# Turning the rows of a routed feed-forward three blocks ahead, into four pairs of half buffers

## The chip, the cores and the metric

The kernel runs on one core of one Trainium2 chip. The metric is the device time of one execution in microseconds; runs are compared by their median. One execution was also taken by the hardware profiler, and all rows of the trace come from that one.

## The reference

128 sequences of 128 tokens pass through one layer of a small language model: a token embedding, attention under a sparse causal mask, and a feed-forward part in which each row goes through two of eight experts. The change touches the feed-forward part alone:

```python
topk_val, topk_idx = jax.lax.top_k(logits, TOP_K)          # TOP_K = 2 of 8 experts
weights = jax.nn.softmax(topk_val, axis=-1)
...
h = jnp.einsum('btd,efd->btef', x, fc1_w) + fc1_b          # d = 128, f = 512
h1, h2 = jnp.split(h, 2, axis=-1)
a = jax.nn.silu(h1) * h2
y = jnp.einsum('bteh,edh->bted', a, fc2_w) + fc2_b
out = jnp.einsum('bted,bte->btd', y, cw)
```

The layer's output is its input plus `out`, for 16384 rows of 128 numbers.

## The kernel before

The kernel computes only the two chosen experts of each row. The rows are sorted by expert through DRAM: a list `xs[k]` for each choice k, in which each expert's rows stand together, cut into blocks of 256 rows (`BLK`). There are two passes (`TOPK`): blocks 0 to 71 serve the first choice, blocks 72 to 142 the second (`LAST` is 142), 143 blocks in all. A loop turn is 8 blocks (`XBUFS`); j is the block's place in its turn, and z = j % 2. Each row carries its normed input, the sum so far, its two gate weights and the places where it goes next.

Each engine runs the blocks in its own fixed order, and semaphores tie them together. For block n:

- SP (`load_rows`, L431 to L435) loads the 256 rows into buffer `xt[j]`, after the writes of the block that used this buffer 8 blocks before have landed (`added[j]`). The buffers are the attention part's `v` and `kT`, by which names they appear in the trace.
- TensorE (`block_of`, L1422 to L1437) waits for the low half of tile n, for the weights and for the gate of block n−1, and runs fc1 side 0 (six matmuls of L1235 to L1237), then fc1 side 1 (six more), then fc2 of block n−1 (`fc2`, L1409 to L1420: a matmul for the bias at L1414 and eight rows of L1418). Ahead of fc2 it waits for `actT` of block n−1 and for the earlier use of the accumulator. Last come the two transposes (`rows_in`, L1390 to L1397, the matmuls at L1396) that turn the rows of block n+2 into a tile of PSUM, one of the two banks in `XB`.
- ACT (`block_of`, L714 to L725) takes the silu of side 0 (L720) when fc1 side 0 has signalled, copies biases and low weight parts for block n+3 (L711, L712), and copies the turned tile of block n+2 to its high half, `x3_hi` (`halve`, L701 to L705).
- DVE (`turn`, L1167 to L1183) makes `actT` from side 1 and the silu (L1143, two instructions), casts the high weight parts of block n+3 (`high_part`, L1165), multiplies the result of fc2 of block n−1 by the gate weight and adds it to the rows (`give`, L1133, two instructions), and subtracts the high half from the turned tile, which gives the low half `x3_lo` (`rest`, L1124 to L1127). fc1 works with both halves in three products.
- POOL (`write_rows`, L661 to L668) waits for `give` and writes the block's rows back with two indirect DMAs (L666): in pass 0 to the second list, in pass 1 to the output.

So the high and low halves of two tiles exist at a time, and a tile is turned two blocks before it is used:

```python
x3_hi = [xT_hi[0][:, 0:BLK], xT_hi[1][:, 0:BLK]]; x3_lo = [xT_lo[0][:, 0:BLK], xT_lo[1][:, 0:BLK]]
...
            def halve(n, z):
                act.wait_ge(x3T_full, LEAD + n + 1)
                act.wait_ge(h2_full, LEAD + n - 1)
```

At the start of each pass tiles 0 and 1 are turned ahead of the loop. DVE and TensorE have the first and the last turn of a pass written out and the turns between them as a hardware loop; ACT has only the last turn written out.

Of the kernel before, what the change touches and what calls it, by code (L numbers as in the profile page):

```python
# [23 lines left out]
GB = 4  # L24
OB = 2 * GB
BLK = 256
PART = D + 2
ROW = 2 * PART
TOKEN, BASE, TARGET = D + 1, PART, ROW - 1
# [7 lines left out]
XBUFS = 8  # L37
WBUFS = 4
MASKED = -1.0e38
EPS = 1e-5  # L40
LEAD = 64
# [112 lines left out]
def build(nc, a, out, codes_dram, xs, spare, nseq):  # L154
# [7 lines left out]
    PH = NT // BLK + EXPERTS  # L162
    R = NT + BLK
    PR = EXPERTS * (R + BLK)
    LAST = TOPK * PH - 2
    TRASH = LISTS + EXPERTS
    ctx = ExitStack()
    with ctx:
# [49 lines left out]
        def scratch(room, parts, cols, dt=F32):  # L218
# [70 lines left out]
        pad_rows = sb("pad_rows", [S, 2, 2, ROW])  # L289
        xt = [t[:].rearrange("p a b -> p (a b)")[:, m * 2 * ROW:(m + 1) * 2 * ROW].rearrange("p (r c) -> p r c", r=2)  # L290
              for t in (*v, kT[0]) for m in range(GB * HEADS * HD // (2 * ROW))][0:XBUFS]
        x3_hi = [xT_hi[0][:, 0:BLK], xT_hi[1][:, 0:BLK]]; x3_lo = [xT_lo[0][:, 0:BLK], xT_lo[1][:, 0:BLK]]
        gate = [masked[1][:, 4 * i:4 * i + 4].rearrange("p (a b) s -> p a (b s)", a=2) for i in range(2)]
        actT = [probsT[:, 4 * i:4 * i + 4].rearrange("p (a b) s -> p a (b s)", a=2) for i in range(2)]

# [383 lines left out]
        def _(act):  # L679
# [18 lines left out]
                act.sem_inc(s, LEAD)  # L698
            act.wait_ge(s_zero, 1)

            def halve(n, z):  # L701

                act.wait_ge(x3T_full, LEAD + n + 1)
                act.wait_ge(h2_full, LEAD + n - 1)
                nc.scalar.copy(x3_hi[z], ps[:, XB[z], 0:BLK]).then_inc(x3hi_ready, 1)  # L705

            def weights(n, j, e):

                act.wait_ge(actT_ready, LEAD + 2 * (n - WBUFS + 1))
                carry_wait(act)  # L710
                nc.scalar.copy(b1_now[j % WBUFS][:], b1_all[:, bass.ds(e * 4, 4)])  # L711
                nc.scalar.copy(w1_now[j % WBUFS][:, FC1:W1ROW], w1_parts[:, bass.ds(e, 1), FC1:W1ROW].bitcast(F32).rearrange("p a c -> p (a c)")).then_inc(low_ready, 1)  # L712

            def block_of(n, j, experts, last=False, ahead=True):  # L714

                z = j % 2
                act.wait_ge(h1_full, LEAD + n + 1)
                act.wait_ge(actT_ready, LEAD + 2 * (n - 1))
                for f in range(2):
                    nc.scalar.activation(gate[z][:, f], ps[:, H1[z], f * BLK:(f + 1) * BLK], ACT.Silu,  # L720
                                         bias=b1_now[j % WBUFS][:, f:f + 1]).then_inc(gate_ready, 1)
                if ahead:
                    weights(n + WBUFS - 1, (j + WBUFS - 1) % XBUFS, (experts >> (3 * j)) & (EXPERTS - 1))
                if not last:
                    halve(n + 2, z)  # L725

            def step(o, st, opening=False):
                kind, i = st[0], st[1]
# [90 lines left out]
            for k in range(TOPK):  # L819
                for n in range(2):  # L820
                    halve(k * PH + n, n)
                with act.Fori(k * PH // XBUFS, (k + 1) * PH // XBUFS - 1) as i:
                    experts = experts_of(i)
                    for j in range(XBUFS):
                        block_of(XBUFS * i + j, j, experts)
                if k == 0:
                    act.wait_ge(experts_ready, LEAD + TOPK)
                experts = experts_of((k + 1) * PH // XBUFS - 1)
                for n in range((k + 1) * PH - XBUFS, min((k + 1) * PH, LAST + 1)):
                    block_of(n, n % XBUFS, experts, last=(n + 2 > (PH - 1, LAST)[k]), ahead=(n + WBUFS - 1 <= LAST))  # L830


        @block.vector
        def _(dve):
# [286 lines left out]
                link_table(V.tensor_reduce(tab_p1[:, ms], tab_p[:, ms], AX, ALU.add))  # L1121
                V.tensor_copy(table_p[:, ms], tab_p1[:, ms]).then_inc(experts_ready, 1)

            def rest(n, z):  # L1124

                dve.wait_ge(x3hi_ready, LEAD + n + 1)
                V.tensor_tensor(x3_lo[z], ps[:, XB[z], 0:BLK], x3_hi[z].bitcast(F32), ALU.subtract).then_inc(x3lo_ready, 1)  # L1127

            def give(k, i, j):

# [36 lines left out]
            def turn(k, i, before, first=False, last=False):  # L1167

                if last and k == 0:
                    dve.wait_ge(experts_ready, LEAD + TOPK)  # L1170
                experts = dve.value_load(table_p[0:1, bass.ds(i, 1)], min_val=0, max_val=EXPERTS ** XBUFS - 1)
                ends = last and k == TOPK - 1
                for j in range(XBUFS - 1 if ends else XBUFS):
                    n = XBUFS * i + j
                    block_of(n, j)
                    if not ends or n + WBUFS - 1 <= LAST:
                        high_part(j + WBUFS - 1, (experts >> (3 * j)) & (EXPERTS - 1))
                    if j > 0:
                        give(k, i, j - 1)
                    elif not first:  # L1180
                        give(k, before, XBUFS - 1)
                    if not last or n + 2 <= (PH - 1, LAST)[k]:
                        rest(n + 2, j % 2)  # L1183

            dve.wait_ge(s_w1hi, EXPERTS)
            dve.wait_ge(experts_ready, LEAD + 1)
# [13 lines left out]
        def _(pe):  # L1200
# [198 lines left out]
            def fc1(i, j, side):  # L1399

                z, bank, full = j % 2, (H1, H2)[side], (h1_full, h2_full)[side]
                for f in range(2):
                    cols = slice(side * HID + f * 128, side * HID + (f + 1) * 128)
                    lows = slice(FC1 + side * HID + f * 128, FC1 + side * HID + (f + 1) * 128)
                    ins = three(ps[:, bank[z], f * BLK:(f + 1) * BLK], w1_now[j % WBUFS][:, cols], w1_now[j % WBUFS][:, lows],
                                x3_hi[z], x3_lo[z])
                ins.then_inc(full, 1)

            def fc2(n, j, e):  # L1409
# [12 lines left out]
            def block_of(i, j, first=False, last=False):  # L1422

                n, z = XBUFS * i + j, j % 2
                pe.wait_ge(x3lo_ready, LEAD + n + 1)
                pe.wait_ge(low_ready, LEAD + n + 1)
                pe.wait_ge(high_ready, LEAD + n + 1)
                pe.wait_ge(gate_ready, LEAD + 2 * (n - 1))
                fc1(i, j, 0)
                if not first:  # L1430
                    e = pe.value_load(table_e[0:1, bass.ds(n - 1, 1)], min_val=0, max_val=EXPERTS - 1)
                pe.wait_ge(actT_ready, LEAD + 2 * (n - 1))
                fc1(i, j, 1)
                if not first:
                    fc2(n - 1, (j - 1) % XBUFS, e)
                if not last:
                    rows_in(n + 2, i + (j + 2) // XBUFS, (j + 2) % XBUFS)  # L1437

            for st in first_steps():
                if st == ("key", 0, 0):  # L1440
# [15 lines left out]
            for k in range(TOPK):  # L1456
                pe.wait_ge(table_ready, LEAD + k + 1)
                for n in range(2):
                    rows_in(k * PH + n, k * turns, n)
                for j in range(XBUFS):  # L1460
                    block_of(k * turns, j, first=(j == 0))
                with pe.Fori(k * turns + 1, (k + 1) * turns - 1) as i:
                    for j in range(XBUFS):
                        block_of(i, j)
                for n in range((k + 1) * PH - XBUFS, min((k + 1) * PH, LAST + 1)):
                    block_of((k + 1) * turns - 1, n % XBUFS, last=(n + 2 > (PH - 1, LAST)[k]))
                e = pe.value_load(table_e[0:1, n:n + 1], min_val=0, max_val=EXPERTS - 1)
                fc2(n, n % XBUFS, e)

# [34 lines left out]
```

## Time and profile before

| what | value |
|---|---|
| median of three runs | 1410.54 us (1408.59 to 1410.61) |
| the profiled execution | 1404.5 us, of which the span of instructions is 1402.7 us |
| busy in the span: TensorE, DVE, ACT, POOL | 1204.7, 991.4, 982.6, 753.3 us |
| the feed-forward blocks | about 865 to 1390 us of the span |
| TensorE's idle time ahead of L1235, whole span | 92.8 us |

The busy shares are means over the whole span. The attention part, up to about 865 us, keeps TensorE and ACT busy nearly throughout; in the feed-forward part TensorE shows 70 to 80%, DVE 50 to 60%, ACT 40%, POOL 50%. What the feed-forward part waits for is read from that part alone. Matmul rows overlap: the end of a row is modelled, and a group of rows can end later than the next one starts.

### The profile page before, as it was taken

What the parts mean: (1) busy time and instruction counts of PE and PEld (TensorE: products, weight loads), DVE (VectorE), ACT (ScalarE), POOL (GpSimd) and SP (SyncE); (2) the same over time, 40 slices, a digit from 0 to 9 for tenths busy, and PEclk for the clock granted to TensorE, in tenths of its full rate; (3) what the DMA queues carried; (4) which work ended last, traced back from release to release, by engine and by line L of the source; (5) the groups of instructions that cost most, each with busy time, mean ns of one, the idle gap of its engine ahead of it and who ended that gap; (6) DMA issues with size and microseconds to landing.
All of it is one profiled execution on the core that took longest, in us unless ns stands there. A gap on an engine that the chain in (4) does not pass through costs nothing. (4 is left out here: it accounts for less than half of the span.)

```text
span 1402.7 us, 45360 instructions
## 1 busy us (share of the span) xinstructions
PE 1204.7 (86%) x13125; PEld 1037.3 (74%) x13126; DVE 991.4 (71%) x3799; ACT 982.6 (70%) x3491; POOL 753.3 (54%) x1082
## 2 busy tenths in 40 slices
PE   6899999999999999999999963877787768778774
PEld 4578888878888887888888753777777767777774
DVE  6569888888888888888888766655555545555553
ACT  3799999999999999999999853544444434444442
POOL 6336655555555555555555443555555535555554
PEclk9999999999999999999999996999999989999998
DMA  5240110101010010101001113454444333333331
GB/s 159 77 181 20 42 36 29 46 29 42 29 41 33 31 43 29 42 30 40 33 32 42 43 43 100 140 152 151 146 146 146 121 126 107 110 113 113 105 111 50
DMA packets 68049, 108.97 MB, mean 78 GB/s; under 512 B 12756, under 2 KB 32948, under 8 KB 67860
## 3 DMA queue, kind: packets, MB, share of 16 engines
q1 hardware_dynamic: 50068, 62.67, 15.5%
q0 software_dynamic: 17920, 45.55, 9.0%
q8 instruction: 31, 0.51, 0.1%
q14 instruction: 30, 0.25, 0.1%
HBM read 45.66 MB, written 54.11 MB: 71 GB/s over the span
## 5 line engine op out<-in xcount | busy, mean ns | idle before, releaser
L764 ACT ACTIVATE probs<-ps,neg_max 128x128 f32<-128x128 f32 (+1 forms) x1024 | 337.5, 361 | 10.1 <-DVE neg_max L961 10.0
L1235 PE MATMUL ps<-xT_hi,w_now 128*128 128x256 f32 x572 | 178.7, 312 | 92.8 <-DVE xT_lo L1127 90.3
L705 ACT CAST xT_hi<-ps 128x256 fp32r<-128x256 f32 x143 | 54.3, 379 | 256.8 <-PE ps L1396 226.2
L764 ACT ACTIVATION_READ_ACCUMULATOR probs<-ps,neg_max 128x1 f32 x1024 | 234.1, 229 | 0.0
L574 POOL TENSOR_TENSOR probs<-probs,inv_sums 128x384 f32<-128x384 f32 x120 | 98.8, 823 | 220.6 <-DVE inv_sums L910 220.6
L1235 PEld LDWEIGHTS ps<-xT_hi,w_now 128*128 128x128 f32 x572 | 109.7, 192 | 109.5 <-DVE xT_lo L1127 97.0
L1237 PE MATMUL ps<-xT_hi,w_now 128*128 128x256 f32 x572 | 162.6, 284 | 0.0
L1236 PE MATMUL ps<-xT_lo,w_now 128*128 128x256 f32 x572 | 162.3, 284 | 0.0
L666 POOL DMA_INDIRECT xs<-v x108 | 104.0, 963 | 105.3 <-DVE v L1133 76.0
L631 POOL DMA_INDIRECT xs<-normed,row x128 | 136.7, 1068 | 40.2 <-issue 36.8
L1133 DVE SCALAR_TENSOR_TENSOR v<-ps,v 128x128 f32<-128x128 f32 x216 | 65.7, 347 | 130.9 <-PE ps L1418 122.5
L666 POOL DMA_INDIRECT out_h<-v x108 | 104.1, 964 | 99.0 <-DVE v L1133 70.3
L1143 DVE SCALAR_TENSOR_TENSOR probsT<-ps,b_now,masked 128x256 f32<-128x256 f32 x286 | 124.8, 479 | 42.2 <-PE ps L1237 16.5
L1418 PE MATMUL ps<-w,probsT 128*128 x1144 | 152.3, 276 | 0.0
L1376 PEld LDWEIGHTS ps<-w_o,mixedT 128*128 128x128 f32 x1024 | 136.0, 190 | 9.7 <-issue 2.3
L1363 PEld LDWEIGHTS ps<-probsT,v 128*64 128x64 f32 x2048 | 109.3, 136 | 45.0 <-issue 43.9
L1376 PE MATMUL ps<-w_o,mixedT 128*128 128x136 f32 x1024 | 140.5, 280 | 1.4 <-ACT mixedT L792 1.2
L1418 PEld LDWEIGHTS ps<-w,probsT 128*128 128x128 f32 x1144 | 140.6, 192 | 0.1
L1363 PE MATMUL ps<-probsT,v 128*64 128x128 f32 x2048 | 140.1, 279 | 0.1
L720 ACT ACTIVATE masked<-ps,b_now 128x256 f32<-128x256 f32 x286 | 120.4, 475 | 27.0 <-PE ps L1237 15.9
L773 ACT ACTIVATE probsT<-ps,rstd_now 128x512 f32<-128x512 f32 x128 | 88.2, 689 | 61.7 <-PE ps L1345 41.6
L1328 PEld LDWEIGHTS ps<-kT,qT 64*64 64x64 f32 x4096 | 99.3, 133 | 36.6 <-issue 36.6
(243 smaller groups left out, 3239.4 us busy)
## 6 DMA issues: line engine op xcount, KB each, us to landing
v<-xs SPq DMA_DIRECT2D x108, 260.0 KB
kT<-xs SPq DMA_DIRECT2D x35, 260.0 KB
xs<-pad_rows SPq DMA_DIRECT2D x16, 520.0 KB, 3.0
normed<-h SPq DMA_DIRECT2D x32, 256.0 KB
w_parts<-in_w SPq DMA_DIRECT2D x1, 2048.0 KB, 8.8
xs<-normed,row POOLq DMA_INDIRECT x128
xs<-v POOLq DMA_INDIRECT x108
out_h<-v POOLq DMA_INDIRECT x108
```

The lines of the kernel that those rows point to most:

```text
L631: pool.indirect_dma_start(xs[0], bass.IndirectOffsetOnAxis(ap=row[par][:, j:j + 1].bitcast(U32), axis=0), normed2[par][:, j], None).then_i ...
L666: pool.indirect_dma_start((xs[1], out)[k], bass.IndirectOffsetOnAxis(ap=xt[j][:, r, GOES_TO[k]:GOES_TO[k] + 1].bitcast(U32), axis=0), xt[j ...
L720: nc.scalar.activation(gate[z][:, f], ps[:, H1[z], f * BLK:(f + 1) * BLK], ACT.Silu, bias=b1_now[j % WBUFS][:, f:f + 1]).then_inc(gate_rea ...
L764: ins = nc.scalar.activation(probs_p[par][:, half, slots[n]], ps[:, SCORES + half, slots[n]], ACT.Exp, bias=neg_max[par][:, half, n:n + 1] ...
L1143: V.scalar_tensor_tensor(actT[z][:, f], ps[:, H2[z], f * BLK:(f + 1) * BLK], b1_now[j % WBUFS][:, 2 + f:3 + f], gate[z][:, f], ALU.add, AL ...
L1235: T.matmul(dst, w_hi_, x_hi_, start=True, stop=False)
L1236: T.matmul(dst, w_hi_, x_lo_, start=False, stop=False)
L1237: return T.matmul(dst, w_lo_, x_hi_, start=False, stop=True)
L1328: ins = T.matmul(ps[c * HQ:(c + 1) * HQ, SCORES + e, slots[n]], qT[gp][rows, pair, at + high * HQ:at + high * HQ + HQ], kT[gp][rows, pair, ...
L1363: ins = T.matmul(ps[e * HD:(e + 1) * HD, MIX, pair * S:(pair + 1) * S], v[gp][:, j, head * HD:(head + 1) * HD], probsT[:, e * PAIRS + pair ...
L1376: ins = T.matmul(ps[:, QUERY, 0:D2], mixedT[:, n], w_o[:, n], start=(n == 0), stop=(n == PAIRS - 1))
L1418: ins = T.matmul(ps[:, YB[z], r * D:(r + 1) * D], actT[z][:, half, r * S:(r + 1) * S], w2[:, bass.ds(e * 2 * D + half * D, D)], start=Fals ...
```

## The change

A tile is turned three blocks before its use instead of two. The buffers `xT_hi` and `xT_lo`, 512 columns each, are cut into halves of 256, so that there are four pairs of high and low halves instead of two. At the start of a pass tiles 0 and 1 are turned as before; behind its first block TensorE turns tiles 2 and 3, and from then on each block n turns tile n+3. ACT and DVE copy and subtract in the same order. Since the first block differs, ACT's first turn of each pass is now written out, and its loop begins one turn later. The bank of PSUM still alternates by the tile's parity, and TensorE still waits for the low half of the tile that used the bank before.

```diff
+AHEAD = 3
-        x3_hi = [xT_hi[0][:, 0:BLK], xT_hi[1][:, 0:BLK]]; x3_lo = [xT_lo[0][:, 0:BLK], xT_lo[1][:, 0:BLK]]
+        x3_hi = [t[:, m * BLK:(m + 1) * BLK] for t in xT_hi for m in range(2)]; x3_lo = [t[:, m * BLK:(m + 1) * BLK] for t in xT_lo for m in range(2)]
...
-            def halve(n, z):
+            def halve(n, j):
                 act.wait_ge(x3T_full, LEAD + n + 1)
-                act.wait_ge(h2_full, LEAD + n - 1)
-                nc.scalar.copy(x3_hi[z], ps[:, XB[z], 0:BLK]).then_inc(x3hi_ready, 1)
+                act.wait_ge(h2_full, LEAD + n + 1 - len(x3_hi))
+                nc.scalar.copy(x3_hi[j % len(x3_hi)], ps[:, XB[j % 2], 0:BLK]).then_inc(x3hi_ready, 1)
...
+                if first:
+                    halve(n + 2, j + 2)
                 if not last:
-                    halve(n + 2, z)
+                    halve(n + AHEAD, j + AHEAD)
...
-                with act.Fori(k * PH // XBUFS, (k + 1) * PH // XBUFS - 1) as i:
+                experts = experts_of(k * PH // XBUFS)
+                for j in range(XBUFS):
+                    block_of(k * PH + j, j, experts, first=(j == 0))
+                with act.Fori(k * PH // XBUFS + 1, (k + 1) * PH // XBUFS - 1) as i:
...
-            def rest(n, z):
+            def rest(n, j):
+                m = j % len(x3_hi)
                 dve.wait_ge(x3hi_ready, LEAD + n + 1)
-                V.tensor_tensor(x3_lo[z], ps[:, XB[z], 0:BLK], x3_hi[z].bitcast(F32), ALU.subtract).then_inc(x3lo_ready, 1)
+                V.tensor_tensor(x3_lo[m], ps[:, XB[j % 2], 0:BLK], x3_hi[m].bitcast(F32), ALU.subtract).then_inc(x3lo_ready, 1)
...
-                    if not last or n + 2 <= (PH - 1, LAST)[k]:
-                        rest(n + 2, j % 2)
+                    if first and j == 0:
+                        rest(n + 2, j + 2)
+                    if not last or n + AHEAD <= (PH - 1, LAST)[k]:
+                        rest(n + AHEAD, j + AHEAD)
...
-                                x3_hi[z], x3_lo[z])
+                                x3_hi[j % len(x3_hi)], x3_lo[j % len(x3_hi)])
...
+                if first:
+                    rows_in(n + 2, i, j + 2)
                 if not last:
-                    rows_in(n + 2, i + (j + 2) // XBUFS, (j + 2) % XBUFS)
+                    rows_in(n + AHEAD, i + (j + AHEAD) // XBUFS, (j + AHEAD) % XBUFS)
```

The conditions for the last blocks of a pass change from n + 2 to n + AHEAD in the same way.

## Rows read from the trace of the kernel before

**Rows 1.** Table by stage, second pass: us, busy (x) of PE, PEld, DVE, ACT, POOL, PEclk, DMA share, GB/s.
```profile
1136.00:1388.00 252.00, 200.93 (x1623) 190.97 (x1623) 144.31 (x420) 120.00 (x349) 131.09 (x136) 0.99 0.36 107
```

**Rows 2.** Groups by line, 866 to 1388 us: count, busy, mean ns, idle before and releasers.
```profile
L1235 PE MATMUL ps<-xT_hi,w_now 128*128 128x256 f32 x571 | 178.1, 312 | 92.0 <-DVE xT_lo L1127 89.5 <-issue 2.4
...
L1414 PE MATMUL ps<-b_parts,add_parts 128*128 x143 | 42.3, 296 | 13.0 <-DVE probsT L1143 12.0 <-issue 0.8
...
L705 ACT CAST xT_hi<-ps 128x256 fp32r<-128x256 f32 x141 | 53.5, 380 | 251.5 <-PE ps L1396 221.0 <-remote 26.6 <-issue 4.0
```

**Rows 3.** Timeline of POOL in a steady cycle: start, us, instruction, idle before.
```profile
1313.25 0.96 POOL L666 DMA_INDIRECT out_h<-kT  x1 [2.50 <-DVE kT L1133]
...
1317.04 0.96 POOL L666 DMA_INDIRECT out_h<-v  x1 [0.30 <-issue]
1320.49 0.96 POOL L666 DMA_INDIRECT out_h<-v  x1 [2.49 <-DVE v L1133]
```

**Rows 4.** Timeline of TensorE in the same cycle: fc2(121), fc1(124), fc2(123).
```profile
1314.51 1.05 PE L1418 MATMUL ps<-w,probsT 128*128 x8
...
1320.07 0.39 PE L1235 MATMUL ps<-xT_hi,w_now 128*128 128x256 f32 x1 [1.65 <-DVE xT_lo L1127]
...
1321.76 1.06 PE L1418 MATMUL ps<-w,probsT 128*128 x8
```

**Rows 5.** Timelines of DVE and ACT in the same cycle, from their wake-up.
```profile
1319.08 0.61 DVE L1133 SCALAR_TENSOR_TENSOR v<-ps,v 128x128 f32<-128x128 f32 x2 [3.17 <-PE ps L1418]
1319.60 0.41 DVE L1127 TENSOR_TENSOR xT_lo<-ps,xT_hi 128x256 fp32r<-128x256 f32 x1
1319.93 0.87 DVE L1143 SCALAR_TENSOR_TENSOR probsT<-ps,b_now,masked 128x256 f32<-128x256 f32 x2
...
1321.05 0.61 DVE L1133 SCALAR_TENSOR_TENSOR v<-ps,v 128x128 f32<-128x128 f32 x2
...
1321.95 0.88 DVE L1143 SCALAR_TENSOR_TENSOR probsT<-ps,b_now,masked 128x256 f32<-128x256 f32 x2
...
1319.12 0.37 ACT L705 CAST xT_hi<-ps 128x256 fp32r<-128x256 f32 x1 [3.84 <-PE ps L1396]
```

**Rows 6.** Timelines around two other bursts of POOL in the first pass.
```profile
872.85 0.95 POOL L666 DMA_INDIRECT xs<-v  x1 [15.56 <-DVE v L1133]
...
874.55 0.28 PE L1237 MATMUL ps<-xT_hi,w_now 128*128 128x256 f32 x1
...
875.72 0.84 ACT L720 ACTIVATE masked<-ps,b_now 128x256 f32<-128x256 f32 x2 [1.18 <-PE ps L1237]
...
1091.93 0.96 POOL L666 DMA_INDIRECT xs<-v  x1 [3.51 <-DVE v L1133]
...
1093.24 0.41 PE L1237 MATMUL ps<-xT_hi,w_now 128*128 128x256 f32 x1
...
1093.69 0.84 ACT L720 ACTIVATE masked<-ps,b_now 128x256 f32<-128x256 f32 x2 [0.91 <-PE ps L1237]
```

**Rows 7.** Timeline of TensorE: an fc2 that begins after a wait for actT.
```profile
1204.61 0.38 PE L1414 MATMUL ps<-b_parts,add_parts 128*128 x1 [2.26 <-DVE probsT L1143]
...
1204.82 1.08 PE L1418 MATMUL ps<-w,probsT 128*128 x8
```

**Rows 8.** Timeline of SP: load 128 is the first of these five.
```profile
1320.01 14.93 SPq L435 DMA_DIRECT2D v<-xs  x5
```

**Rows 9.** The page's DMA issues: a store of twice the size, us to landing.
```profile
xs<-pad_rows SPq DMA_DIRECT2D x16, 520.0 KB, 3.0
```

**Rows 10.** Timeline of TensorE: first matmuls of blocks 58 and 66, 108 and 113.
```profile
1071.60 0.36 PE L1235 MATMUL ps<-xT_hi,w_now 128*128 128x256 f32 x1
...
1101.48 0.36 PE L1235 MATMUL ps<-xT_hi,w_now 128*128 128x256 f32 x1
...
1262.95 0.39 PE L1235 MATMUL ps<-xT_hi,w_now 128*128 128x256 f32 x1 [1.69 <-DVE xT_lo L1127]
...
1279.42 0.36 PE L1235 MATMUL ps<-xT_hi,w_now 128*128 128x256 f32 x1
```

More of the change, by code:

```diff
@@ L712, in weights, with block_of @@
                 nc.scalar.copy(w1_now[j % WBUFS][:, FC1:W1ROW], w1_parts[:, bass.ds(e, 1), FC1:W1ROW].bitcast(F32).rearrange("p a c -> p (a c)")).then_inc(low_ready, 1)
-            def block_of(n, j, experts, last=False, ahead=True):
+            def block_of(n, j, experts, first=False, last=False, ahead=True):
                 z = j % 2
@@ L829, in _ @@
                 for n in range((k + 1) * PH - XBUFS, min((k + 1) * PH, LAST + 1)):
-                    block_of(n, n % XBUFS, experts, last=(n + 2 > (PH - 1, LAST)[k]), ahead=(n + WBUFS - 1 <= LAST))
+                    block_of(n, n % XBUFS, experts, last=(n + AHEAD > (PH - 1, LAST)[k]), ahead=(n + WBUFS - 1 <= LAST))
         @block.vector
@@ L1465, in _ @@
                 for n in range((k + 1) * PH - XBUFS, min((k + 1) * PH, LAST + 1)):
-                    block_of((k + 1) * turns - 1, n % XBUFS, last=(n + 2 > (PH - 1, LAST)[k]))
+                    block_of((k + 1) * turns - 1, n % XBUFS, last=(n + AHEAD > (PH - 1, LAST)[k]))
                 e = pe.value_load(table_e[0:1, n:n + 1], min_val=0, max_val=EXPERTS - 1)
```

## The prediction

> **What bounds the kernel now.** Only the feed-forward part is touched, so I first read the table by stage for its second pass [rows 1]. 136 writes of POOL, two a block, make 68 blocks in 252.0 us: 3.71 us a block. TensorE runs at 0.99 of its clock, the 2.4 GHz level, and TensorE's busy time, 200.9 of 252.0 or 2.95 a block, is the largest of all and yet not the stretch. Next I read the groups by line for both passes [rows 2]: TensorE's one large idle time is 92.0 us, nearly all of it before fc1's first matmul (L1235), released by DVE's low half (L1127). That is the wait which turning one block earlier would take away; in front of fc2 (L1414) it idles 13.0 us. But the third row warns: ACT's copy of a turned tile (L705) waits 251.5 us, 221.0 of them for TensorE's transposes. The transposes are late or are seen late.
>
> The timeline tells which. POOL issues its four writes of two blocks without a break from 1313.25 to 1318.00, then waits 2.49 for DVE and starts again at 1320.49 [rows 3]: a cycle of 7.24 us for two blocks, 3.62 each, close to the stage's mean. TensorE's fc2(121) ended by its row at 1314.51 + 1.05 = 1315.56 [rows 4]. Yet DVE's two `give` instructions for it start at 1319.08, after a wait put down to that fc2, and ACT copies the tile at 1319.12, after 3.84 of waiting for the transposes [rows 5]. Both wake within 0.04 us of each other, 1.08 after POOL's last write ended (1318.00), and 3.5 after fc2. So I read: while POOL issues a burst of writes, the semaphores of TensorE's results don't get out; they come together when the burst is over. I call this the hold. From the release DVE needs 1320.49 − 1319.08 = 1.41 until POOL starts the next burst: `give` 0.61, then 0.80 for the signal. The cycle closes: burst 4.75, release 1.08, `give` and signal 1.41, together 7.24. TensorE's wait of 1.65 before 1320.07 is inside it, not its cause: it waits for the tile whose copy ACT could only start at the release.
>
> The hold has an edge. At 872.85 and 1091.93 POOL starts bursts [rows 6]. In the second, side 0 of fc1 ends at 1093.24 + 0.41 = 1093.65, 1.72 after the burst's start, and ACT wakes at 1093.69: the signal got out. In the first it ends at 874.83, 1.98 after the start, and ACT wakes at 875.72, 0.89 late. In the steady cycle fc2(123) ends at 1322.82, 2.33 after 1320.49, and its `give` comes only with the next release.
>
> **The change, part by part.** Each block still has two transposes, one copy on ACT and one subtraction on DVE; they serve tile n+3 instead of n+2, at the same place in each engine's order. Steady cost of instructions: 0.
>
> (a) TensorE's wait at L1235. At the release, ACT and DVE now prepare a tile one block further on, so fc1(124) no longer waits for what starts at 1319.12. TensorE runs fc1(124) inside the hold and then meets fc2(123), which needs `actT`(123). DVE makes that at 1319.93 + 0.87 = 1320.80 [rows 5], since fc1(123)'s signals were held too. So TensorE waits at L1414 instead. When an fc2 begins after such a wait, its rows run from 1204.61 to 1204.82 + 1.08 = 1205.90, 1.29 us [rows 7]. From 1320.80 plus 0.13 for the start (my estimate from the wait that ended there) fc2(123) runs until 1322.22, 0.60 sooner than the 1322.82 of before. If its signal is held all the same, the next release still begins 1.08 after POOL's last write, with the same two `give`s to do: 0 us gained. Behind L1414 in TensorE's queue stand only the transposes of tile 127; ACT and DVE would wait for those until the release anyway.
>
> What gain, then, is hidden? At best all 92.0 us; at least 0; less than 0 if an earlier signal breaks the rhythm (rivals). I take 0, because 1.73 after the burst's start (1322.22 − 1320.49) lies between the signal that got out at 1.72 and the one that was late at 1.98, and because `give`(123) lies behind `actT`(124), which ends at 1321.95 + 0.88 = 1322.83 [rows 5].
>
> (b) The loads. Each tile is wanted a block, 3.62 us, sooner. Row load 128 is issued at 1320.01 [rows 8], once its buffer's earlier writes have landed. The nearest row with a landing time is a store of twice the size, 520 KB, with 3.0 us [rows 9], so I estimate landing by 1323.0; the transposes of tile 128, one block behind 1322.2, come at about 1324.9. Margin some 1.9 us: cost 0; if a landing were 1 us past the margin in every second block it would be at most 71 us, which nothing in the trace suggests. SP's queue holds the same loads in the same order, and POOL's the same writes.
>
> (c) Copying into the four halves: same shapes, same durations, 0. ACT's copy in block n waited for side 1 of fc1 of block n itself and now waits for that of block n−1, which is older: 0, and no later start is possible from it.
>
> (d) The start of each pass: one tile's transposes, copy and subtraction (about 0.4 us on each engine, as the copy and the subtraction of [rows 5]) are moved forward, not added, and fc1 of block 0 does not wait for them. 0, bounds −0.4 to +0.4 each.
>
> (e) ACT's first turn is written out: more code, no more instructions. No row shows what code costs to bring in. The nearest is eight blocks that took 29.88 instead of 28.96 [rows 10], for whatever reason; so at most 0.9 for each of two written-out turns, +1.8, and at least 0, or a little less than 0 as one loop turn falls away. I take 0: ACT idles much of each cycle.
>
> Sum: 0. The profiled execution takes 1404.5 us, a span of 1402.7 and 1.8 around it. The median of the runs is 1410.54, 6.0 above, and I predict on that scale: 1410.5 us.
>
> One rule bears on the reading of (a). The Trainium skill, page "Perfetto Trace Analysis", section "Summary: the profiler window per engine type", says that a TensorE row closes at an estimated end and that semaphore propagation is hidden from the profile. The trace agrees that a row's end isn't its signal: 1315.56 against 1319.08. Were row ends signals, the sum would be −92; by arrivals it is 0.
>
> **The rivals.**
> *Slower: the signal of fc2(123) gets out early.* Then `give`(123) follows `actT`(124) at about 1322.8, before POOL has finished, and POOL goes on with a third block: six writes, five spacings of 1.26 and one of 0.96, 7.28 us. Now DVE's next instruction is the subtraction for tile 127, whose transposes ended some 2.1 after the burst's start and are held. `give`(124) stands behind it. At that release ACT's copy, the subtraction, `actT`(125), the weight cast and then `give` follow one another. In the old cycle [rows 5] the subtraction starts 1319.60 − 1319.12 = 0.48 after the copy did, and from it to the end of the second `give`, 1321.05 + 0.61 = 1321.66, it is 2.06; with 0.8 for the signal that makes 3.4 instead of 1.41. Three blocks take 7.28 + 1.08 + 3.4 = 11.76 against 10.86, and the cycle behind it is the old one: +0.9 per five blocks. Over 143 blocks that is +26; where only half the cycles fall in, +13. For it: one stretch of eight blocks of before took 1101.48 − 1071.60 = 29.88, against 28.96 in the steady cycle [rows 10]. It decides from the point where fc2 ends under about 1.75 after the burst's start.
>
> *Faster: the transposes' signal gets out too.* Then DVE isn't stuck, the six writes are followed by the usual 2.49, and three blocks take 9.77, 3.26 each: −1.1 per three, −52 if always, −13 to −26 in a quarter to a half of the cycles. For it: five blocks of before took 1279.42 − 1262.95 = 16.47, 3.29 each [rows 10]. Against it: those transposes stand behind fc2, later than the edge.
>
> *The change does what its wait says:* TensorE's 92.0 us simply go, to about 1318. Against it stands the common release of ACT and DVE.
>
> **How the numbers follow.** About 0.2%, 2.8 us, is what a measurement of this kernel can tell from no change. Forecast (period unchanged, wait moved): 0.37, of it 0.25 within 0.2% and 0.06 on either side; its own range is 1404 to 1417. Slower rival 0.32; faster rival 0.27; the wait simply gone 0.04. So faster 0.37, same 0.25, slower 0.38. The range runs from −26 to +22, 1384 to 1432: it leaves out the wait gone, the faster rival beyond half of the cycles and the slower one in nearly all, together some 0.2.
>
> **What would show it.** Right: L1235's idle time falls from 92 to under 20 us, a similar sum appears at L1414 from `probsT` L1143, POOL's bursts stay at four writes and 7.24 us apart, ACT's and DVE's wake-ups still stand about 1.1 after each burst. Slower rival: bursts of six, then over 3 us of DVE waiting through L1127 before the next. Faster: bursts of six with 2.49 behind them. Wrong altogether: wake-ups in the middle of bursts, or TensorE waiting at L1396 for row loads.

## The result and the profile after

The changed kernel takes 1424.26 us (median of 10 runs, 1416.96 to 1428.50) against 1408.43 us for the kernel before (10 runs beside it): a ratio of 1.0105, 95% interval 1.0084 to 1.0125. It is slower by about 15 us. The profiled execution took 1425.6 us, a span of 1423.9. That is 21.2 more than before, so the two profiled executions lie further apart than the medians; 18.5 of it stand between POOL's first and last write of a block.

The table by stage of the changed kernel, for its two passes (columns as in [rows 1]):

```profile
868.00:1135.00 267.00, 223.45 (x1649) 215.44 (x1649) 147.60 (x426) 124.02 (x358) 135.74 (x140) 0.90 0.45 137
1146.00:1408.00 262.00, 217.62 (x1612) 211.14 (x1611) 143.82 (x416) 121.25 (x347) 131.31 (x136) 0.89 0.34 103
```

136 writes of the second pass now take 262 us, 3.85 a block instead of 3.71 [rows 1]. TensorE's granted clock went from 0.97 in the first pass and 0.99 in the second to 0.90 and 0.89, and its busy time grew with that, though it runs the same matmuls.

The groups by line of the changed kernel, 868 to 1408 us (L1244 is fc1's first matmul, L1423 fc2's first, L706 ACT's copy of a turned tile, L667 POOL's writes):

```profile
L1244 PE MATMUL ps<-xT_hi,w_now 128*128 128x256 f32 x571 | 184.4, 323 | 3.0 <-issue 2.9
...
L667 POOL DMA_INDIRECT xs<-v x108 | 104.5, 968 | 103.8 <-DVE v L1140 75.3 <-issue 28.2 <-DVE kT L1140 0.3
L667 POOL DMA_INDIRECT out_h<-v x104 | 100.2, 964 | 100.1 <-DVE v L1140 72.9 <-issue 27.2
...
L706 ACT CAST xT_hi<-ps 128x256 fp32r<-128x256 f32 x141 | 53.2, 377 | 178.2 <-PE ps L1405 116.6 <-remote 53.7 <-issue 7.4
L1423 PE MATMUL ps<-b_parts,add_parts 128*128 x141 | 47.7, 338 | 74.7 <-DVE probsT L1150 73.9 <-issue 0.9
...
L667 POOL DMA_INDIRECT xs<-kT x36 | 35.1, 974 | 38.8 <-DVE kT L1140 30.0 <-issue 8.8
L667 POOL DMA_INDIRECT out_h<-kT x32 | 31.1, 972 | 33.6 <-DVE kT L1140 26.1 <-issue 6.9 <-DVE v L1140 0.6
```

TensorE's wait ahead of fc1 is gone, 92.0 to 3.0 us [rows 2], and most of it stands ahead of fc2 now, 13.0 to 74.7. POOL's idle time ahead of its writes is 103.8 + 100.1 + 38.8 + 33.6 = 276.3 us in these four groups; the same four groups of before had 105.3 + 97.7 + 30.2 + 26.5 = 259.7. The 16.6 us between them are most of the 18.5 that the stage lost in these two profiles. That alone names no cause, since any loss in this stage would show as idle time of POOL; what fills the longer gaps has to be read.

Where POOL waits longer is seen in one cycle of the second pass. POOL's timeline, then TensorE's (fc2(78), the transposes of tile 82, fc1(80) with the last matmul of its side 0, fc2(79)), then DVE's (`give`(78), the subtraction for tile 82, `actT`(80), `give`(79)) and ACT's (the copy of tile 82, the silu of block 80):

```profile
1169.50 0.96 POOL L667 DMA_INDIRECT out_h<-v  x1 [2.44 <-DVE v L1140]
...
1175.84 0.96 POOL L667 DMA_INDIRECT out_h<-kT  x1 [0.30 <-issue]
1180.98 0.96 POOL L667 DMA_INDIRECT out_h<-kT  x1 [4.18 <-DVE kT L1140]
...
1188.25 0.96 POOL L667 DMA_INDIRECT out_h<-v  x1 [2.52 <-DVE v L1140]
```

```profile
1170.02 0.38 PE L1423 MATMUL ps<-b_parts,add_parts 128*128 x1 [0.88 <-DVE probsT L1150]
1170.23 1.07 PE L1427 MATMUL ps<-w,probsT 128*128 x8
1171.14 0.38 PE L1405 MATMUL ps<-ident,v 128*128 128x128 f32 x2
...
1171.96 0.28 PE L1246 MATMUL ps<-xT_hi,w_now 128*128 128x256 f32 x1
...
1179.55 0.58 PE L1423 MATMUL ps<-b_parts,add_parts 128*128 x1 [3.94 <-DVE probsT L1150]
1179.92 1.91 PE L1427 MATMUL ps<-w,probsT 128*128 x8
```

```profile
1172.09 0.61 DVE L1140 SCALAR_TENSOR_TENSOR kT<-ps,kT 128x128 f32<-128x128 f32 x2
1172.61 0.42 DVE L1134 TENSOR_TENSOR xT_lo<-ps,xT_hi 128x256 fp32r<-128x256 f32 x1
1178.44 0.88 DVE L1150 SCALAR_TENSOR_TENSOR probsT<-ps,b_now,masked 128x256 f32<-128x256 f32 x2 [5.42 <-ACT masked L721]
1179.23 0.42 DVE L1172 CAST w_now<-w_parts 128x512 fp32r x1
1179.56 0.61 DVE L1140 SCALAR_TENSOR_TENSOR kT<-ps,kT 128x128 f32<-128x128 f32 x2
```

```profile
1171.58 0.37 ACT L706 CAST xT_hi<-ps 128x256 fp32r<-128x256 f32 x1
1177.52 0.84 ACT L721 ACTIVATE masked<-ps,b_now 128x256 f32<-128x256 f32 x2 [5.57 <-remote]
```

POOL starts at 1169.50 and writes without a break until 1176.80: six writes. fc2(78) ends at 1170.23 + 1.07 = 1171.30, 1.80 behind the burst's start, and its signal gets out: `give`(78) follows at 1172.09, as soon as DVE is free, and POOL takes that block too. The transposes, ending 2.02 behind the start, get out as well. Side 0 of fc1(80) ends at 1171.96 + 0.28 = 1172.24, 2.74 behind the start, and is held: ACT wakes at 1177.52, 0.72 after the burst. Now `give`(79), for which fc2 was done long ago, stands on DVE behind `actT`(80), and that behind ACT's silu. `give` starts 2.04 after the release, POOL 1.42 later. The gap is 4.18 us where 2.49 was the rule [rows 3].

Counted from POOL's timeline (a burst is a run of writes less than 0.9 us apart; the few bursts of other lengths are not listed, and gaps between the passes are left out):

| kernel | bursts | of two / four / six | median gap behind a six / a four | sum of all gaps, us |
|---|---|---|---|---|
| before | 72 | 4 / 61 / 2 | 3.51 (one value) / 2.47 | 166.5 |
| changed | 66 | 3 / 44 / 15 | 4.37 / 2.50 | 183.5 |

The gaps grew by 17.0 us. A burst of six with its gap takes 7.28 + 4.37 = 11.65 us for three blocks; the old cycle makes three in 10.86. Three bursts of four have a gap of some 3.7 as well, by the same order on DVE. Fifteen times 0.79 and three times 1.2 are some 15 us, about the whole loss.

The order on DVE decides the gap. In the changed kernel, 23 gaps behind bursts of four and six have DVE wake from its wait at `give`, and none of them is longer than 2.61 us; 19 have it wake at `actT`, 16 of them longer than 2.9, with a median of 4.15.

### The profile page after: what moved, and what is told of

It is laid out like the page before. It is cut to its first block and busy times, and to the rows that moved or that the text cites. A ratio compares the mean times of both kernels' runs of the same rounds, so it can differ in the third digit from the quotient of the medians.

```text
span 1423.9 us, 45248 instructions
## 1 busy us (share of the span) xinstructions
PE 1244.6 (87%) x13125; PEld 1080.6 (76%) x13126; DVE 994.4 (70%) x3799; ACT 986.5 (69%) x3491; POOL 756.3 (53%) x1082
## 5 line engine op out<-in xcount | busy, mean ns | idle before, releaser
L1244 PE MATMUL ps<-xT_hi,w_now 128*128 128x256 f32 x572 | 184.9, 323 | 3.9 <-issue 2.9
L706 ACT CAST xT_hi<-ps 128x256 fp32r<-128x256 f32 x143 | 53.9, 377 | 183.3 <-PE ps L1405 121.7
L1246 PE MATMUL ps<-xT_hi,w_now 128*128 128x256 f32 x572 | 171.0, 299 | 5.2 <-issue 5.0
L1245 PE MATMUL ps<-xT_lo,w_now 128*128 128x256 f32 x572 | 171.5, 300 | 2.6 <-issue 2.6
L1427 PE MATMUL ps<-w,probsT 128*128 x1144 | 168.8, 296 | 0.0
L667 POOL DMA_INDIRECT xs<-v x108 | 104.5, 968 | 103.8 <-DVE v L1140 75.3
L667 POOL DMA_INDIRECT out_h<-v x108 | 104.0, 963 | 103.2 <-DVE v L1140 75.1
L1427 PEld LDWEIGHTS ps<-w,probsT 128*128 128x128 f32 x1144 | 156.7, 211 | 0.1
L1337 PE MATMUL ps<-kT,qT 64*64 64x128 f32 (+1 forms) x4096 | 115.9, 250 | 11.0 <-ACT probs L767 9.1
L966 DVE TENSOR_REDUCE neg_max<-ps 128x4 f32<-128x512 f32 x128 | 88.5, 691 | 51.4 <-PE ps L1342 51.2
```

Source lines behind the costliest of these rows:

```text
L667: pool.indirect_dma_start((xs[1], out)[k], bass.IndirectOffsetOnAxis(ap=xt[j][:, r, GOES_TO[k]:GOES_TO[k] + 1].bitcast(U32), axis=0), xt[j ...
L1244: T.matmul(dst, w_hi_, x_hi_, start=True, stop=False)
L1245: T.matmul(dst, w_hi_, x_lo_, start=False, stop=False)
L1246: return T.matmul(dst, w_lo_, x_hi_, start=False, stop=True)
L1337: ins = T.matmul(ps[c * HQ:(c + 1) * HQ, SCORES + e, slots[n]], qT[gp][rows, pair, at + high * HQ:at + high * HQ + HQ], kT[gp][rows, pair, ...
L1427: ins = T.matmul(ps[:, YB[z], r * D:(r + 1) * D], actT[z][:, half, r * S:(r + 1) * S], w2[:, bass.ds(e * 2 * D + half * D, D)], start=Fals ...
```

## The experiments

The theory is that of the slower rival, as the trace corrects it: fc2's signal gets out before the hold, POOL's burst grows to six writes, and at its end DVE has to make `actT`, with ACT's silu ahead of it, before it can give. Three others were kept: that the written-out turn or the buffers cost the time, that TensorE's own time or its low clock does, and that the late wake-ups have nothing to do with POOL's writes.

**1. All but the turning ahead.**

```diff
-AHEAD = 3
+AHEAD = 2
...
-                if first:
-                    halve(n + 2, j + 2)
...
-                if first:
-                    rows_in(n + 2, i, j + 2)
```

> The changed kernel with everything but the turning ahead: four pairs of half buffers and ACT's first turn written out stay, a tile is again turned two blocks ahead. Burst theory (the time is lost because fc2 now signals early, POOL's bursts grow to six writes, and at their end DVE has to make actT before it can give): bursts of four writes as before, at most 2 of six, TensorE's wait back at fc1, 1404 to 1413 us. Code theory (the written-out turn or the four buffers cost the time): stays at 1419 to 1428. Clock theory (the time is lost because TensorE falls to 1.2 GHz behind its longer waits): as burst theory, 1404 to 1413.

Measured: 1409.60 us, ratio to before 0.9993 (0.9983 to 1.0003). Of 71 bursts 61 are of four and 2 of six, and in its groups by line the wait is back ahead of fc1:

```profile
L1240 PE MATMUL ps<-xT_hi,w_now 128*128 128x256 f32 x572 | 179.7, 314 | 90.3 <-DVE xT_lo L1132 89.7 <-issue 0.5
```

The four pairs of halves and the written-out turn cost nothing that can be measured. The 15 us come from turning three ahead.

**2. fc2 later, by six matmuls.**

```diff
+                for m in range(6):
+                    T.matmul(ps[:, YB[z], 0:D], actT[z][:, m % 2, 0:S], w2[:, bass.ds(e * 2 * D, D)], start=True, stop=True, skip_group_check=True)
                 T.matmul(ps[:, YB[z], 0:2 * D], add_parts[:], b2_parts[:, bass.ds(e, 1)].broadcast_to([128, 2, D]), start=True, stop=False,
                          skip_group_check=True)
```

> The changed kernel with six more matmuls of 128 columns ahead of each fc2, behind its wait for actT, into the accumulator that fc2 then clears: some 0.7 us of TensorE work more per block, 100 us in all, and fc2's end from 1.73 to about 2.4 us behind the start of POOL's burst. Burst theory: fc2's signal is held again, bursts of six go down from 15 to at most 4, and the kernel gets faster by the work added: 1404 to 1416 us. Rival (TensorE's own time sets the end, the low clock included): slower than the 1424 of the changed kernel by 20 to 100 us, 1445 to 1525.

Measured: 1463.31 us, ratio 1.0377 (1.0360 to 1.0395). The expectation of the burst theory was missed, and the time lies in the range of its rival. TensorE's timeline says why (L1424 is the added line, twelve rows for six matmuls):

```profile
1001.78 1.50 PE L1424 MATMUL ps<-w,probsT 128*128 x12
1003.04 0.36 PE L1425 MATMUL ps<-b_parts,add_parts 128*128 x1
...
1005.77 1.50 PE L1424 MATMUL ps<-w,probsT 128*128 x12
```

The six take 1003.04 − 1001.78 = 1.26 us, not 0.7, a block takes 1005.77 − 1001.78 = 3.99, and TensorE doesn't wait in between: here it is the bound, and 130 of 138 bursts have two writes. So the run shows only that the dose was too large; it says nothing of what bounds the changed kernel.

**3. The same, by three matmuls.** The edit is `range(3)` in place of `range(6)`.

> The changed kernel with three extra matmuls ahead of each fc2 instead of six. The run with six showed 1.26 us for them from the first to the next line's start, so that TensorE's own work of 4.0 us a block set the period; three are 0.63 us, TensorE 3.3 us a block, under the 3.62 of POOL's cycle, and fc2's end goes from 1.73 to about 2.36 us behind the start of a burst. Burst theory: held again, bursts of six from 15 down to at most 5, faster than the changed kernel by work added: 1406 to 1418 us. Rival (TensorE's own time sets the end in the changed kernel): 1424 plus 90 us of work, or at least 1440.

Measured: 1417.36 us (six runs, 1412.35 to 1426.30), ratio 1.0060 (1.0027 to 1.0094). Bursts of six fell from 15 to 3, and a kernel with 0.63 us of TensorE work more in each block, 90 us in all, was not slower but by the medians 7 us faster than the changed kernel, though the intervals of the two overlap. That speaks against TensorE's own time as the cause. It is the upper end of what the burst theory gave: 12 bursts of two and 7 gaps of some 3.7 us behind bursts of four, with DVE at `actT` first, came instead, so the delay only half restores the old rhythm. The profiled execution was one of its slower ones, 1423.24 us, and its gaps sum to 182.8 us, hardly less than in the changed kernel: fewer bursts of six alone don't bring the time back.

**4. TensorE's work cut in the kernel before.** Two of fc1's three products are left out.

```diff
-                    ins = three(ps[:, bank[z], f * BLK:(f + 1) * BLK], w1_now[j % WBUFS][:, cols], w1_now[j % WBUFS][:, lows],
-                                x3_hi[z], x3_lo[z])
+                    ins = T.matmul(ps[:, bank[z], f * BLK:(f + 1) * BLK], w1_now[j % WBUFS][:, cols], x3_hi[z], start=True, stop=True)
```

> The kernel before with one of fc1's three products (the other two, with the low halves, are left out): some 0.95 us of TensorE work less per block, 135 us in all; nothing is turned further ahead. Burst theory: POOL's cycle doesn't get shorter than 7.24 us by that; fc2 now ends about 1.7 us behind a burst's start, as in the changed kernel, and bursts of six appear, 8 to 25 of them, with gaps of 3.4 to 4.6 us behind them: 1405 to 1435 us, not faster than before. TensorE theory (its work or its wait bounds the stage): 1290 to 1370 us.

Measured: 1407.76 us, ratio 0.9973 (0.9958 to 0.9988): 4 us for some 135 us of matmuls taken away. Its table by stage, and POOL's timeline in the second pass:

```profile
868.00:1120.00 252.00, 172.47 (x1037) 154.33 (x1036) 143.92 (x413) 120.70 (x344) 131.69 (x136) 0.84 0.47 141
```

```profile
1200.87 0.96 POOL L666 DMA_INDIRECT out_h<-v  x1 [4.27 <-DVE v L1133]
...
1207.20 0.96 POOL L666 DMA_INDIRECT out_h<-v  x1 [0.31 <-issue]
1212.58 0.96 POOL L666 DMA_INDIRECT out_h<-v  x1 [4.42 <-DVE v L1133]
```

So TensorE's work is not what bounds the kernel before. And an fc2 that ends earlier brings the bursts of six without any turning ahead: 30 of 58, more than the 8 to 25 expected, with a median gap of 4.05 us behind them. Six writes and 4.05 us are 11.33 us for three blocks, worse than the old cycle, but six bursts with a gap of 1.3 to 2.9 us stand among them and nearly even it out: all gaps sum to 171.5 us, 5.0 more than before. The expected "not faster than before" was missed by a little. The granted clock is 0.84 here, lower than in the changed kernel, and the time is not above that of before: a low clock need not cost time where TensorE isn't the bound.

**5. `give` ahead of the cast, in the changed kernel.** DVE's `give` and `high_part` change places in every block.

```diff
-                    if not ends or n + WBUFS - 1 <= LAST:
-                        high_part(j + WBUFS - 1, (experts >> (3 * j)) & (EXPERTS - 1))
                     if j > 0:
                         give(k, i, j - 1)
                     elif not first:
                         give(k, before, XBUFS - 1)
+                    if not ends or n + WBUFS - 1 <= LAST:
+                        high_part(j + WBUFS - 1, (experts >> (3 * j)) & (EXPERTS - 1))
```

> The changed kernel with DVE's give ahead of its cast of the next weights (0.33 us from start to start) in every block. Burst theory: the gap behind a burst of six is the chain silu, actT, cast, give, signal; without the cast it goes from about 4.4 to 4.1 us, the gap behind the usual burst of four stays at 2.5; 15 to 18 such gaps, 5 to 6 us less: 1417 to 1421 us against the changed kernel's 1424. Clock theory: the gaps don't matter, no change, 1422 to 1427.

Measured: 1422.07 us (four runs), ratio 1.0076 (1.0050 to 1.0102). DVE's and POOL's timelines at the end of a burst of six:

```profile
1205.54 0.88 DVE L1150 SCALAR_TENSOR_TENSOR probsT<-ps,b_now,masked 128x256 f32<-128x256 f32 x2 [5.10 <-remote]
1206.34 0.60 DVE L1140 SCALAR_TENSOR_TENSOR kT<-ps,kT 128x128 f32<-128x128 f32 x2
```

```profile
1207.75 0.96 POOL L667 DMA_INDIRECT out_h<-kT  x1 [3.71 <-DVE kT L1140]
```

`give` now follows `actT` directly: from the start of `actT` to POOL's write it is 2.21 us, where it was 1180.98 − 1178.44 = 2.54 in the burst shown of the changed kernel. The median gap behind a six went from 4.37 to 3.85. In the sum of gaps that is 178.0 against 183.5 us. The time moved the way the theory said, by 2 us at the medians instead of 5 to 6, and the intervals of the two kernels overlap: 18 bursts of six and nine long gaps behind fours instead of 15 and three took part of it back. The gap's make-up is shown; a gain in the time is not.

**6. Each half of a block handed to POOL by itself, in the kernel before.**

```diff
-                pool.wait_ge(y_ready, LEAD + XBUFS * i + j + 1)
-                carry_wait(pool)
                 for r in range(2):
+                    pool.wait_ge(y_ready, LEAD + 2 * XBUFS * i + 2 * j + r + 1)
+                    carry_wait(pool)
...
-                ins.then_inc(y_ready, 1)
+                    ins.then_inc(y_ready, 1)
...
-                pe.wait_ge(y_ready, LEAD + n - 1)
+                pe.wait_ge(y_ready, LEAD + 2 * (n - 1))
```

> The kernel before, with DVE's two give instructions signalling one by one, so that POOL writes a block's first half while DVE makes the second. Burst theory: the chain from the release to POOL's next start is the path, and it gets shorter by one give, 0.26 to 0.30 us for each of 71 bursts: 18 to 21 us less, 1388 to 1394 us, cycles of 6.95 instead of 7.24 us; less gain, or none, where fc2 then ends nearer to the burst's start and bursts of six appear (up to 1410). Rival (TensorE's wait for the tile bounds the stage): within 3 us of before, 1407 to 1413.

Measured: 1398.92 us, ratio 0.9932 (0.9911 to 0.9952). POOL's timeline in the second pass:

```profile
1315.89 1.01 POOL L666 DMA_INDIRECT out_h<-v  x1 [2.04 <-DVE v L1133]
...
1318.48 1.16 POOL L666 DMA_INDIRECT out_h<-v  x1 [0.30 <-issue]
1319.94 0.96 POOL L666 DMA_INDIRECT out_h<-v  x1 [0.30 <-issue]
1322.90 1.01 POOL L666 DMA_INDIRECT out_h<-v  x1 [2.00 <-DVE v L1133]
...
1329.91 1.01 POOL L666 DMA_INDIRECT out_h<-v  x1 [2.00 <-DVE v L1133]
```

The gap shrank from 2.49 to 2.00 here (median 2.08 behind a four), but the four writes take 5.01 instead of 4.75 (the first 1.01 and the third 1.16; why was not tried), so the cycle is 7.01 us instead of 7.24. TensorE's wait ahead of fc1 is still 88.9 us. The path from the release to POOL's next write sets the period, as the theory has it; TensorE's wait does not. This kernel is 10 us faster than the one before at the medians, where 18 to 21 were expected.

**7. The same in the changed kernel with `give` ahead of the cast.**

> The changed kernel with give ahead of the cast (1422 us by itself) and give signalling each half. Burst theory: 0.26 to 0.30 us less behind each of 64 bursts, 17 to 19 us: 1403 to 1407 us; gaps behind a burst of six from 3.9 to 3.6, behind one of four from 2.5 to 2.2. Rival: no change, 1419 to 1425.

Measured: 1425.14 us (four runs), ratio 1.0103 (1.0068 to 1.0138): a miss. Bursts of six went down to 9, but 31 of 53 bursts of four now have a gap of about 3.09 us behind them, DVE at `actT` first, so the shorter hand-over was given back. POOL's gaps sum to 186.0 us. This is the order on DVE again. In the profiles of the two kernels and of experiments 1 and 3 to 7 together, none of the 287 gaps in which DVE wakes at `give` is longer than 2.62 us, and 116 of the 125 in which it wakes at `actT` are longer than 2.9.

**8. Smaller writes in the second pass of the kernel before.**

```diff
-                                            bass.IndirectOffsetOnAxis(ap=xt[j][:, r, GOES_TO[k]:GOES_TO[k] + 1].bitcast(U32), axis=0),
+                                            bass.IndirectOffsetOnAxis(ap=xt[j][0:(S, 64)[k], r, GOES_TO[k]:GOES_TO[k] + 1].bitcast(U32), axis=0),
```

The rows that are written are cut to 64 partitions in the same way, so half of the second pass's output rows are left out.

> The kernel before, with the writes of the second pass covering 64 of 128 partitions: half of the second pass's rows of the output are left out, everything else stays, and the first pass is the control. Burst theory: if a write of 64 rows takes POOL less than the 0.96 us of 128, the cycle of two blocks gets shorter by four times the difference (at 0.5 us: from 7.24 to 5.4), down to TensorE's 5.3 at the least; the second pass goes from 252 us to 190 to 230, the first stays at 254. If POOL's time doesn't depend on the rows, nothing changes. Rival (the tile's chain PE, ACT, DVE bounds the stage by itself): 250 to 254 us in the second pass however long POOL's writes are.

Measured: 1409.98 us, ratio 1.0011 (0.9994 to 1.0027). A write of 64 rows takes POOL 0.90 to 0.92 us on the mean where one of 128 took 0.96. By the expectation four times the difference, some 0.2 us, should have come off each cycle, 5 to 8 us off the pass. Nothing came off: from its first to its last write the second pass took 253.0 us, before 250.9. That is in the range of the rival, too. One cycle, POOL and then DVE:

```profile
1259.92 0.90 POOL L666 DMA_INDIRECT out_h<-v  x1 [2.21 <-DVE v L1133]
...
1263.64 0.90 POOL L666 DMA_INDIRECT out_h<-v  x1 [0.30 <-issue]
```

```profile
1265.73 0.61 DVE L1133 SCALAR_TENSOR_TENSOR v<-ps,v 128x128 f32<-128x128 f32 x2 [3.16 <-PE ps L1418]
```

The burst is shorter, 4.62 us, but DVE wakes 5.81 behind its start, where before it was 1319.08 − 1313.25 = 5.83. The same holds for the medians over the second pass: the first wake-up of ACT or DVE stands 5.83 behind the start of a burst of four before, 5.80 here, and 5.86 in experiment 6, where the four writes take longer, 5.00 us. So the release does not follow the end of POOL's last row by 1.08, as the prediction had it, but stands some 5.8 us behind the burst's start whatever the rows last; what sets it was not found. That fits experiment 6, whose cycle got shorter although its writes got longer.

**9 and 10. A pause on POOL behind each block's writes, in the kernel before and in the changed one.**

```diff
...
+                pool.tensor_tensor(rstd2[:], var_eps2[:], minus_half[:], ALU.pow).then_inc(paused, 1)
+                pool.wait_ge(paused, LEAD + XBUFS * i + j + 1)
```

> The kernel before, with a small power operation of POOL's own (its like took 1.04 us ahead of the routing) and a wait for it behind the two writes of each block, so that POOL never issues more than two writes in a row. Burst theory: TensorE's signals get out in each pause, some 1.1 us behind the second write; POOL's period becomes 2.5 + 1.3 to 1.6 us a block, 3.8 to 4.1, so the kernel gets slower by 15 to 55 us (1424 to 1465), and yet TensorE's idle time ahead of fc1 goes from 92 to under 45 us although nothing is turned earlier. Rival (the tile's way through PE, ACT and DVE is slow by itself, POOL's writes don't matter to it): ACT's copy still starts 3 us and more behind the transposes in most blocks, and the idle time ahead of fc1 stays at 80 us or grows with the period.

> The changed kernel with the same pause. Burst theory: no bursts of six, no gaps of 4 us with DVE behind actT; POOL's own period sets the end as in the kernel before with the pause, and the two are within 1% of each other. Clock theory or code theory: it stays some 1% slower than the kernel before with the pause.

Measured: 1513.42 us, ratio 1.0725 (1.0701 to 1.0748), and 1515.68 us, ratio 1.0736 (1.0714 to 1.0757). In the kernel before with the pause, the timelines of POOL (L669 is the pause), TensorE and ACT, and two groups by line (L1237 is fc1's first matmul, L1398 are the transposes):

```profile
1003.91 1.03 POOL L666 DMA_INDIRECT xs<-kT  x1 [0.90 <-POOL rstd L669]
...
1006.30 1.04 POOL L669 TENSOR_TENSOR rstd<-var_eps,minus_half 128x4 f32<-128x4 f32 x1
1008.25 1.03 POOL L666 DMA_INDIRECT xs<-kT  x1 [0.91 <-POOL rstd L669]
```

```profile
1006.24 0.44 PE L1398 MATMUL ps<-ident,v 128*128 128x128 f32 x2 [1.15 <-DMA v<-xs]
```

```profile
1006.72 0.37 ACT L707 CAST xT_hi<-ps 128x256 fp32r<-128x256 f32 x1 [2.11 <-issue]
```

```profile
L1237 PE MATMUL ps<-xT_hi,w_now 128*128 128x256 f32 x572 | 185.9, 325 | 4.5 <-issue 2.7 <-DVE xT_lo L1129 0.8
...
L1398 PE MATMUL ps<-ident,v 128*128 128x128 f32 x212 | 47.2, 306 | 127.1 <-DMA v<-xs 103.7 <-issue 23.2
```

The transposes end at 1006.68 and ACT has them at 1006.72, in a pause that began at 1006.30. In the kernel before, the copy of [rows 5] came 3.34 us behind the end of its transposes, 1315.78. Of 131 copies for which ACT waits, 128 start within 0.2 us of the transposes' end. So the way from TensorE to ACT is not slow by itself: with POOL's writes two by two, the late signals are gone.

The wait ahead of fc1 is 4.5 us with tiles still turned two blocks ahead, but that shows little, since TensorE now waits in front of the transposes instead, over 100 us for row loads. Behind that stands POOL. Two writes, the pause and the idle time behind it take it 1008.25 − 1003.91 = 4.34 us a block, more than the 3.8 to 4.1 expected, and it waits for DVE only some 33 us in all. The loads, which by the code wait for the writes of eight blocks before, follow POOL's pace. So the price was mis-sized on POOL, 101 us instead of 15 to 55. And that the two kernels differ by 0.15% under the pause, instead of 1.05%, was expected but tells little: POOL alone sets the pace in both and would hide a loss elsewhere.

## Why the prediction was wrong

The forecast of no change failed at one step, the choice in part (a): that fc2(123)'s signal, at 1.73 us behind a burst's start, would be held all the same. In the changed kernel an fc2 that ended at 1.80, and transposes that ended at 2.02, got out. The choice had little behind it: 1.73 stood at the signal that got out at 1.72, and under the edge of about 1.75 that the prediction itself gave. Over the whole trace the edge for fc2 lies at about 1.9. In ten of the fifteen bursts of six an fc2 ended 1.73 to 1.89 behind the start and `give` followed within 0.8; those that ended 1.90 to 2.12 behind a start were held, one at 1.73 was held too, and three at 2.28 to 2.84 got out. Held at 1.90 (POOL's burst, fc2, `give` 3.90 behind fc2's end):

```profile
1023.13 0.96 POOL L667 DMA_INDIRECT xs<-kT  x1 [2.61 <-DVE kT L1140]
```

```profile
1023.98 1.05 PE L1427 MATMUL ps<-w,probsT 128*128 x8
```

```profile
1028.93 0.61 DVE L1140 SCALAR_TENSOR_TENSOR v<-ps,v 128x128 f32<-128x128 f32 x2 [3.15 <-PE ps L1427]
```

The prediction's second reason, that `give` stands behind `actT`, did not hold the period either: `give`(78) came 1172.09 − 1169.50 = 2.59 behind the burst's start, in time for POOL. With 15 bursts of six among 66 the period did not stay. The measured time lies outside the forecast's own range, 1404 to 1417, and inside the whole range only because that takes in the rivals.

What came is the slower rival, at about the size given for half of the cycles: +13, against the measured ratio's 15 us. Its burst of 7.28 us was right (1169.50 to 1176.80 is 7.30), its gap of 1.08 + 3.4 = 4.5 nearly (4.18 here, median 4.37; the terms of the 3.4 add up to 3.34). One link of it was wrong: it had DVE caught at the subtraction for the next tile. In the burst shown that subtraction was done at 1173.03, and DVE was caught at `actT`, behind a silu whose matmuls were held. So that the size came out so near is in part luck. By the same fact the faster rival was worked out wrongly: its condition, transposes getting out, was met here, and the gap was long all the same, as `give` stands behind `actT` too. Experiment 5 shows that the cast was part of that gap: without it the median went from 4.37 to 3.85. No run took the whole 15 us back with the turning ahead kept; that the gaps make the loss is read from the traces and their sum.

Right were: that the wait moves (92.0 to 3.0 ahead of fc1, 13.0 to 74.7 ahead of fc2), that its removal gains nothing, that the row loads stay in time, and that buffers and the written-out turn cost 0 (experiment 1). TensorE's 92 us were no bound: in the changed kernel they went and it got slower, in experiment 6 they stayed at 88.9 and it got faster. Nor was its work: in experiment 4 some 135 us of it went and 4 came back. The Trainium skill, "Perfetto Trace Analysis", section "Summary: the profiler window per engine type", gives a TensorE row an estimated end and leaves the semaphore's way out of the profile. The traces agree: DVE saw fc2 3.5 us behind its row's end in the kernel before, and ACT the transposes 0.04 behind theirs in experiment 9, with the same matmuls.

Not foreseen was the clock. The table of two stretches of the changed kernel, in the burst shown and behind TensorE's wait of 3.94 us:

```profile
1170.00:1175.00 5.00, 4.99 (x43) 4.99 (x44) 3.02 (x10) 1.82 (x6) 3.78 (x5) 1.00 0.47 135
1180.00:1184.00 4.00, 4.00 (x21) 4.00 (x21) 2.65 (x8) 1.36 (x5) 2.41 (x3) 0.50 0.36 101
```

Behind the wait TensorE ran at 0.50, the 1.2 GHz level, where it had 1.00, and its eight rows of fc2 took 1.91 us instead of 1.07. Over the passes that makes the 0.90 of the result. That it cost little of the 15 us is in part argued: POOL's gap behind the slow fc2 above is 2.52, as ever, and the gaps that are long consist of steps on ACT and DVE. The profiled execution of experiment 3 speaks for it too. It ran at 0.97 and 0.98 in the two passes, though with 90 us more work on TensorE, and still took 1423.24 us, with long gaps where DVE stood at `actT`. No run took the low clock away and left everything else.

## What to carry to other kernels

A wait that ends at the same moment as the waits of two other engines need not be the cause; find what lets all three go, and look from there for the path to the next round. Removing the follower's wait gained nothing here and shifted a signal over an edge that had kept the rhythm. Before moving work forward on one engine, look what stands on the next engine's queue ahead of the instruction that starts the bottleneck: here one `actT` ahead of `give`, with the silu before it and the cast behind, cost 1.7 to 1.9 us each time, while handing over halves, a change on the path, gained 10 us.

## What the hardware showed unexpectedly

- An fc2 of TensorE was seen by DVE 3.5 us late (fc2 [rows 4], `give` [rows 5]) while POOL issued four indirect writes in a row; in a pause of POOL, ACT saw the transposes 0.04 us after their row's end.
- The late wake-ups came 5.80 to 5.86 us (medians) behind the start of four writes, whether the writes took 4.64, 4.75 or 5.00 us.
- An indirect write of 64 rows took POOL 0.90 to 0.92 us, one of 128 rows 0.96.
- TensorE with a third of fc1's matmuls ran at a granted clock of 0.84 instead of 0.97 in the first pass, and the kernel was not slower for it.
